# A graph network on one core: the edge stage's running maximum with the next edge's penalty, and counting's bank offsets from a table

**Trace summary.** How to read it: one execution, slowest core, us unless ns; L and a number is a source line. 1 busy time by engine, 2 the same in 40 slices (tenths; PEclk the granted TensorE clock), 3 DMA queues, 4 the chain that set the end, 5 groups by cost and what they waited for, 6 DMA issues and landing times. The chain is left out here.

```text
span 3236.7 us, 40212 instructions
## 1 busy us (share of the span) xinstructions
PE 1996.3 (62%) x6867; PEld 991.9 (31%) x6868; DVE 2362.5 (73%) x4532; ACT 1830.5 (57%) x2347; POOL 1057.7 (33%) x984
## 2 busy tenths in 40 slices
PE   3477676617777746754884666666666666661546
PEld 1122222213222222211223333333334443430536
DVE  3788888666999967876992777777777777775544
ACT  0155555515777734435882777777778777771010
POOL 1000000000010101101321777777777777773000
PEclk8666766655555559886995777777777777775778
DMA  2133333302555549952551555555555555551616
GB/s 80 37 121 121 121 124 119 136 11 81 202 202 202 206 188 360 372 210 94 211 202 40 155 162 164 163 166 161 171 170 168 164 167 162 164 160 55 232 62 227
DMA packets 288619, 511.07 MB, mean 158 GB/s; under 512 B 39166, under 2 KB 237646, under 8 KB 272518
## 3 DMA queue, kind: packets, MB, share of 16 engines
q1 hardware_dynamic: 254694, 415.04, 36.6%
q0 software_dynamic: 26688, 54.65, 7.1%
q10 hardware_dynamic: 7200, 40.96, 3.3%
HBM read 303.06 MB, written 209.91 MB: 158 GB/s over the span
## 5 line engine op out<-in xcount | busy, mean ns | idle before, releaser
L1767 POOL DMA_INDIRECT es_got<-w,es_idx x808 | 883.2, 1093 | 347.5 <-issue 343.6
L1364 PE MATMUL acc<-src_hot,dst_hot 128*128 128x401 f16 x1008 | 351.7, 468 | 147.2 <-DVE src_hot L1341 96.2
L1902 PE MATMUL en_pv<-en_sq,avg 128*128 128x512 f32 x202 | 199.8, 1091 | 372.4 <-ACT en_sq L2009 372.4
L802 PE MATMUL pd_dn<-hT,pd_lhs 66*128 66x512 f32 (+1 forms) x350 | 282.8, 989 | 104.7 <-DVE pd_m L858 94.5
L1341 DVE TENSOR_SCALAR src_hot<-iota,col_key 128x400 f16<-128x400 f16 x1008 | 321.3, 319 | 0.0
L1339 DVE TENSOR_SCALAR dst_hot<-iota_blk,row_key 128x128 f16<-128x128 f16 x1008 | 253.6, 252 | 81.0 <-PE acc L1364 80.5
L1393 ACT COPY cbuf<-acc 128x401 f32<-128x401 f32 x200 | 98.6, 493 | 225.8 <-PE acc L1364 211.7
L1364 PEld LDWEIGHTS acc<-src_hot,dst_hot 128*128 128x128 f16 x1008 | 102.0, 101 | 396.9 <-issue 392.6
L2037 ACT COPY es_rows<-es_rp 128x512 f32<-128x512 f32 x202 | 118.4, 586 | 172.2 <-PE es_rp L1884 171.0
L1965 DVE TENSOR_TENSOR es_lg<-es_dn,es_w2p 128x512 f32<-128x512 f32 x101 | 69.5, 688 | 199.3 <-PE es_w2p L1858 197.0
L1034 PE MATMUL ns_acc<-ns_w,ns_val 128*65 128x512 f32 (+1 forms) x350 | 158.9, 604 | 68.4 <-DVE ns_w L994 68.4
(11 more groups left out here) (494 smaller groups left out, 4770.9 us busy)
## 6 DMA issues: line engine op xcount, KB each, us to landing
rows<-es_rows SPq DMA_DIRECT2D x202, 256.0 KB, 2.7
counts_part<-cbuf SPq DMA_DIRECT2D x50, 800.0 KB, 3.7
pd_cnt<-counts_part SPq DMA_DIRECT2D x25, 1600.0 KB, 9.4
near<-pd_out SPq DMA_DIRECT2D x25, 1600.0 KB, 6.2
ns_near<-near SPq DMA_DIRECT2D x25, 1600.0 KB, 9.8
ns_cnt<-counts_part SPq DMA_DIRECT2D x25, 1600.0 KB, 6.7
ss_cnt<-counts_part SPq DMA_DIRECT2D x25, 1600.0 KB, 6.6
n_ct<-turned ACTq DMA_DIRECT2D x50, 800.0 KB, 6.1
```

Source lines behind the costliest of these rows:

```text
L802: nc.tensor.matmul(dn[:, i, 0:w], lhs[:, s, :], k["hT"][0:W66, 0, a:a + w], start=True, stop=True).then_inc(prods, 1)
L1364: last = nc.tensor.matmul(acc[:, bass.ds(banks[i], 1), 0:PART + 1], dst_hot[:, s, i, :], src_hot[:, s, i, 0:PART + 1], start=False, stop=F ...
L1767: pool.indirect_dma_start(got[:, s, t, half * 2 * F:(half + 1) * 2 * F], None, d["w23"], bass.IndirectOffsetOnAxis(ap=idx[:, s, half, t:t ...
L1902: nc.tensor.matmul(pv[:, :], avg[:, :], sq[:, :], start=True, stop=True).then_inc(var, 1)
```

**Starting point.**

| what | us |
|---|---|
| median of 3 runs | 3235.49 |
| the profiled execution | 3238.59 |
| its span, first to last instruction | 3236.7 |
| busy in it: PE / DVE / ACT / POOL | 1996.3 / 2362.5 / 1830.5 / 1057.7 |

**Task.**

```python
edge_index = jnp.stack([src, dst])
x = _layernorm(x + _L0_gnn_ref(x, L0_gnn_W, L0_gnn_c, edge_index), axis=-1)
x = _layernorm(x + _L1_gnn_ref(x, L1_gnn_W, L1_gnn_a, edge_index), axis=-1)
x = _layernorm(x + _L2_gnn_ref(src, dst, x, edge_attr_3, ...), axis=-1)
x = _layernorm(x + _L3_gnn_ref(x, edge_index, ...), axis=-1)
```

```python
logits = w1[target] - w2[source] + d          # d: a small network on the edge's three attributes
seg_max = jax.ops.segment_max(logits, target, num_segments=m)
e = jnp.exp(logits - seg_max[target])
denom = jax.ops.segment_sum(e, target, num_segments=m)
a = e / denom[target]
out = jax.ops.segment_sum(a * (w3[source] + d), target, num_segments=m)
```

**Modification.** In **counting** the packed word is given up. Two tables take its place: `newest`, the count of windows that must have been cleared, one integer for each batch, and `places`, the offset in elements of each item's bank in PSUM (512 times the window's number modulo 8), one integer for each item. PE loads one register from the first and eight from the second with each batch, without a check of their bounds, and uses each offset as it is. On DVE the packing goes, and two small instructions write the tables behind the mask that was there.

In the **edge stage** the scan takes the maximum first and adds the penalty of the next edge behind it, `m = max(m, lg) + pen_next`, so that a state that enters an edge already holds that edge's penalty. `pen` is loaded from one element further on, and `starts` gets one element more in each row (and is stored by four DMAs instead of one). One difference, `rise = lg - m_before`, gives both exponents: `e = min(rise, 0)`, and the decay is the exponential of `-max(rise, 0)`, whose sign ACT applies as its scale. The maximum itself is no longer in a tile, so SP stores the state `m_before` as `top_plane` and the logits as a second plane, `lg_plane`; DVE waits for both stores of two steps before, now ahead of line 1965. The wait for the last reader of `pen` goes, since the scan is the last. At the **end of edges** the logits at the seam are gathered too, and a maximum of the two is taken.

```diff
...
@@ -311,16 +311,9 @@
                 then(STT(out=last_w[:, :], in0=last_w[:, :], scalar=float(NW), in1=win1[0:1, :], op0=ALU.mult, op1=ALU.add))
                 then(TS(last_w[:, :], last_w[:, :], -1.0, None, ALU.add))
                 then(V.tensor_copy(banki[:, :], last_w[:, :]))
-                then(TS(top[:, :], banki[:, BATCH - 1:NITEM:BATCH], 3, None, ALU.arith_shift_right))
-                then(TS(top[:, :], top[:, :], 3 * BATCH, None, ALU.logical_shift_left))
-                then(TS(banki[:, :], banki[:, :], BATCH - 1, None, ALU.bitwise_and))
-                for i in range(2, BATCH):
-                    then(V.memset(octal[:, i:i + 1], float(8**i)))
-                then(V.tensor_copy(bankf[:, :, :].rearrange("p a b -> p (a b)"), banki[:, :]))
-                then(TT(bankf[:, :, :], bankf[:, :, :], octal[:, :].unsqueeze(1).to_broadcast([1, NBATCH, BATCH]), ALU.mult))
-                then(V.tensor_reduce(word[:, :], bankf[:, :, :], AX.X, ALU.add))
-                then(V.tensor_copy(k["batches"][:, :], word[:, :]))
-                then(TT(k["batches"][:, :], k["batches"][:, :], top[:, :], ALU.bitwise_or))
+                then(TS(k["newest"][:, :], last_w[:, BATCH - 1:NITEM:BATCH], 1.0, None, ALU.add))
+                then(TS(banki[:, :], banki[:, :], 2 * GW - 1, None, ALU.bitwise_and))
+                then(TS(k["places"][:, :], banki[:, :], BANK_BITS, None, ALU.logical_shift_left))
...
                 sp.wait_ge(flags, 1)
-                sp.dma_start(d["starts"].rearrange("h (p e) -> (h p) e", e=NT), starts[:, :]).then_inc(stored, 16)
+                for h in range(2):
+                    sp.dma_start(d["starts"][h, 0:EP // 2].rearrange("(p e) -> p e", e=NT),
+                                 starts[h * F:(h + 1) * F, :]).then_inc(stored, 16)
+                    sp.dma_start(d["starts"][h:h + 1, EP // 2:EP // 2 + 1], starts[0:1, 0:1]).then_inc(stored, 16)
...
                     for s in range(RING):
                         b = RING * h + s
-                        word = pe.value_load(k["batches"][0:1, bass.ds(b, 1)], min_val=0, max_val=2**31 - 1)
-                        banks = [(word >> 3 * i & 7).with_bounds(min_val=0, max_val=7) for i in range(BATCH)]
-                        newest = ((word >> 3 * BATCH << 3) + banks[BATCH - 1]).with_bounds(min_val=0, max_val=NW - 1)
-                        pe.wait_ge(cleared, newest + 1)
+                        newest = pe.value_load(k["newest"][0:1, bass.ds(b, 1)], min_val=1, max_val=NW)
+                        _, places = nc.values_load_multi_w_load_instructions(
+                            k["places"][0:1, bass.ds(BATCH * b, BATCH)], engines=(mybir.EngineType.PE,),
+                            min_val=0, max_val=7 * BANK,
+                            skip_runtime_bounds_check_because="written as BANK times (window & 7)")
+                        pe.wait_ge(cleared, newest)
                         for i in range(BATCH):
                             if i % 4 == 0:
                                 pe.wait_ge(hot, BATCH * b + i + 4)
-                            last = nc.tensor.matmul(acc[:, bass.ds(banks[i], 1), 0:PART + 1], dst_hot[:, s, i, :],
+                            last = nc.tensor.matmul(flat[:, bass.ds(places[i], PART + 1)], dst_hot[:, s, i, :],
                                                     src_hot[:, s, i, 0:PART + 1],
                                                     start=False, stop=False, skip_group_check=True)
                             if i == BATCH - 1:
...
-                                     d["starts"][half:half + 1, bass.ds(c * BANK, BANK)].to_broadcast([F, BANK]))\
+                                     d["starts"][half:half + 1, bass.ds(c * BANK + 1, BANK)].to_broadcast([F, BANK]))\
...
                         store_counts(h + s - 1, 1 - s)
+                    sp.wait_ge(lg_ready, c + 1)
+                    sp.sem_inc(passed, 1)
+                    sp.dma_start(d["lg_plane"][:, bass.ds(c * BANK, BANK)], lg[:, s, :]).then_inc(tops_stored[s], 16)
                     sp.wait_ge(max_ready, c + 1)
                     sp.sem_inc(passed, 1)
-                    sp.dma_start(d["top_plane"][:, bass.ds(c * BANK, BANK)], mx[:, s, 1:BANK + 1])\
+                    sp.dma_start(d["top_plane"][:, bass.ds(c * BANK, BANK)], mx[:, s, 0:BANK])\
                       .then_inc(tops_stored[s], 16)
                     if left >= 2:
-                        sp.wait_ge(pen_used, c + 1)
-                        sp.sem_inc(passed, 1)
                         load_penalty(h + 1, s)
...
                     dve.wait_ge(gathered[s], 16 * 2 * CT * h + 16 * 2 * CT)
+                    dve.wait_ge(tops_stored[s], 32 * h)
                     nc.vector.tensor_tensor(lg[:, s, :], dn[:, s, :], w2p[:, :], ALU.subtract).then_inc(lg_ready, 1)
...
 
                     dve.wait_ge(pen_loaded[s], 32 * h + 32)
-                    dve.wait_ge(tops_stored[s], 16 * h)
                     nc.vector.tensor_copy(mx[:, s, 0:1], mx[:, o, BANK:BANK + 1]).then_inc(carry, 1)
                     dve.wait_ge(lg_ready, c + 1)
-                    nc.vector.tensor_tensor_scan(mx[:, s, 1:BANK + 1], pen[:, s, :], lg[:, s, :],
-                                                 mx[:, o, BANK:BANK + 1], ALU.add, ALU.max).then_inc(max_ready, 1)
+                    nc.vector.tensor_tensor_scan(mx[:, s, 1:BANK + 1], lg[:, s, :], pen[:, s, :],
+                                                 mx[:, o, BANK:BANK + 1], ALU.max, ALU.add).then_inc(max_ready, 1)
                     dve.wait_ge(carry, c + 1)
                     dve.wait_ge(max_ready, c + 1)
 
-                    nc.vector.tensor_tensor(e[:, s, :], lg[:, s, :], mx[:, s, 1:BANK + 1], ALU.subtract).then_inc(e_in, 1)
-                    nc.vector.tensor_tensor(dec[:, s, :], pen[:, s, :], mx[:, s, 0:BANK], ALU.add).then_inc(pen_used, 1)
-                    dve.wait_ge(pen_used, c + 1)
-                    nc.vector.tensor_tensor(dec[:, s, :], dec[:, s, :], mx[:, s, 1:BANK + 1],
-                                            ALU.subtract).then_inc(dec_in, 1)
+                    nc.vector.tensor_tensor(dec[:, s, :], lg[:, s, :], mx[:, s, 0:BANK], ALU.subtract).then_inc(rise, 1)
+                    dve.wait_ge(rise, c + 1)
+                    nc.vector.tensor_scalar(e[:, s, :], dec[:, s, :], 0.0, None, ALU.min).then_inc(e_in, 1)
+                    dve.wait_ge(e_in, c + 1)
+                    nc.vector.tensor_scalar(dec[:, s, :], dec[:, s, :], 0.0, None, ALU.max).then_inc(dec_in, 1)
                     dve.wait_ge(e_ready, c + 1)
                     dve.wait_ge(v3_ready, c + 1)
                     nc.vector.tensor_tensor(ev[:, s, :], e[:, s, :], v3[:, s, :], ALU.mult).then_inc(ev_ready, 1)
...
-                    nc.scalar.activation(dec[:, s, :], dec[:, s, :], ACT.Exp).then_inc(dec_ready, 1)
+                    nc.scalar.activation(dec[:, s, :], dec[:, s, :], ACT.Exp, scale=-1.0).then_inc(dec_ready, 1)
...
                 sp.dma_start(tops[:, 1:3], d["top_plane"][:, EP // 2 - 2:EP // 2]).then_inc(loaded, 16)
+                sp.dma_start(lasts[:, 1:3], d["lg_plane"][:, EP // 2 - 2:EP // 2]).then_inc(loaded, 16)
...
-                dve.wait_ge(loaded, 32)
-                dve.wait_ge(top_got, 16)
+                dve.wait_ge(loaded, 48)
+                dve.wait_ge(top_got, 32)
+                then(TT(tops[:, :], tops[:, :], lasts[:, :], ALU.max))
                 then(TS(diag[:, 0, :], k["ident"][:, F:2 * F], tops[:, 0:1], None, ALU.mult))
                 then(TS(diag[:, 1, :], k["ident"][:, 0:F], tops[:, 2:3], None, ALU.mult), "diag")
...
                     if b == 4:
                         pool.wait_ge(dsem, steps["dve"]["spot"])
-                        pool.indirect_dma_start(tops[:, 0:1], None,
-                                                d["top_plane"].rearrange("p (e o) -> (p e) o", o=1),
-                                                bass.IndirectOffsetOnAxis(ap=spot[:, 0:1], axis=0)).then_inc(top_got, 16)
+                        for got_, plane_ in ((tops, "top_plane"), (lasts, "lg_plane")):
+                            pool.indirect_dma_start(got_[:, 0:1], None,
+                                                    d[plane_].rearrange("p (e o) -> (p e) o", o=1),
+                                                    bass.IndirectOffsetOnAxis(ap=spot[:, 0:1], axis=0)).then_inc(top_got, 16)
...
```

30 lines of the change are left out of this document (16 added, 14 removed).

**Estimate beforehand.** Counting was taken as bound by PE's sequencer, the edge stage by a chain through DVE, ACT and PE, with POOL close under. Counting -68, tables -3, edge stage -20, end of edges +1.3: -90 us, 3146 us; range 3110 to 3240.

**Effect.** New time over old: 0.9641, so faster.

The changed kernel took 3119.51 us in the median against 3235.49 us of the kernel before, run beside it; the ratio of the runs is 0.9641, 95% interval [0.9601, 0.9681]. The change is faster by 3.6%, inside the predicted range and 26 us under the forecast of 3146. The profiled execution took 3119.74 us with a span of 3117.9; the span fell by 118.8 us where the sum said 90.

What follows compares the result with a forecast made beforehand.

Steps and rivals of the forecast that it cites:

- The bound of counting before: Counting: register operations on PE's sequencer, about 0.10 us each, set the pace of the matmuls, 3.94 us a batch.
- What bounds counting after: Counting: DVE sets the pace, PE needing less; 3.4 us a batch taken, 68 us less.
- PE's term: Counting: PE's need after the change, 2.5 + 0.31 + 0.17 = 2.98 us a batch.
- DVE's term: Counting: DVE's need without its 80.5 us of waiting, 3.30 us a batch.
- the seven spacings of a batch: Counting: gaps between a batch's eight matmuls; six of seven fall from 0.32 to 0.125 us, minus 1.17.
- The sign that the forecast gave for being right: Counting: DVE without waits for PE, weight loads 0.13 to 0.34 us apart, a stage of some 430 us.
- The rivals on registers: Counting's eight-register load: half a trip per further register, about 3229 us, chance 0.10; a trip each, about 3514 us, 0.07.
- the slower rival: Counting: each register of the load pays a full trip, 6.3 us a batch, about 3514 us; chance 0.07.
- The forecast of -3: Tables: two DVE instructions replace thirteen small ones, so all behind moves up by 2.7 to 3.1 us.
- The chain: Edge stage: DVE, ACT and PE steps from subtraction to subtraction are the bound; shortens 0.3 us a step, 30 us.
- The mis-sized term: Edge stage: single-tensor passes hold POOL's gathers by 0 to 0.7 us a step, so 20 us less was taken, not 30.
- The rival that was built on full holds: Edge stage: POOL paces it, single-tensor passes holding gathers fully, stage 33 us longer, kernel 3199 us; chance 0.10.

Runs made afterwards that it cites:

- the counting part alone: Kernel before with only the bank-offset tables, two register loads a batch and short table chain: 3157.38 us, ratio 0.9746.
- the halved comparison: Changed kernel with DVE comparing only 200 of 400 columns: 3124.66 us, ratio 0.9644; together with one load of 27 registers per three batches: 3075.93 us, 0.9478.
- the rows of nine words: Changed kernel with one nine-register load a batch: rows 36 bytes apart 3241.2 us, ratio 0.9994; rows 48 bytes apart 3109.64 us, 0.9576.

**Why the prediction was right, and where it was not.**

*The bound of counting before* was read rightly. In its trace the first weight load of a batch follows the end of the word's load by 0.99 to 1.11 us in all 126 batches, however long DVE's comparisons had been done. Without the shifts and masks on PE's sequencer the stage is 80.6 us shorter; the counting part alone reproduces it, with 81 us for the kernel.

*What bounds counting after* was the wrong step, hidden by a near-coincidence. The forecast had PE at 2.98 and DVE at 3.30 us a batch. Measured, PE needs 3.31 and DVE 3.17. PE's term was too small because the load of eight was taken as one trip of 0.307 us: it is 0.592 in quiet (+0.28), and loads that take longer than in quiet add 0.16 + 0.34 = 0.50 for the two instead of 0.34 (+0.16); 2.98 + 0.28 + 0.16 = 3.42, 0.11 over the measured 3.31. The other terms come this close only on balance: the seven spacings of a batch, 7 x 0.125 = 0.88 us in the forecast, take 1.29 in the mean, and what is left of the sum came out 0.53 lower. DVE's term was too large: the 3.30 came from subtracting all of DVE's waiting from the stage, while its own batch is 3.17 in the median. That the stage came out near the forecast, 3.30 against 3.40, although another engine than the named one bounds it, is in part luck. The sign that the forecast gave for being right, a DVE that no longer waits for PE, appeared although PE was the bound: with two bounds 5% apart DVE hardly waits. Only the halved comparison told them apart.

*The rivals on registers.* Between one trip and a trip each lies the truth: (0.592 - 0.307)/7 = 0.04 us per further register, which fits one trip for four words of an aligned row. The point from which the slower rival decides, 0.14 us per further register, was nearer than it looked: by the rows of nine words, a table whose rows began off a multiple of 16 bytes would have paid an estimated 0.24. The Trainium skill ("Runtime: NRT & Kernel Launch", section "Instruction fetch mechanics") gives about 200 ns for each register even in bulk, for loads from HBM; the unaligned rows here come near it with 0.24 us a word, the aligned ones do not.

*Tables.* The forecast of -3 did not come in this profile. Two rows of the timeline after, to be held against the earlier trace rows:

```profile
95.93 0.35 DVE L318 CAST drops<-tps 1x200 int32<-1x200 f32 x1
...
97.59 1.21 DVE L321 COPY item_src<-tps 128x1008 f32<-128x1008 f32 x1 [1.31 <-PE tps L225]
```

DVE reached the copy of the drops 0.9 us earlier, but then waited for the picking matmuls, which the forecast had left at 94.09: they began at 69.93 instead of 68.32 and ended at 97.48, at a granted clock of 0.87 instead of 0.94. The first counting matmul starts 0.6 us later than before. Over the kernels of this study with the short tables it starts between 135.0 and 142.3 us, so a term of 3 us can't be told from the spread.

*Edge stage.* The chain came as costed: the second exponential starts 4.53 us behind the subtraction instead of 4.84 (means over 60 steps), 0.31 where 0.31 was worked out. The mis-sized term is POOL. Of the 30 us that the chain gives, 10 were taken off for single-tensor passes that hold gathers. They hardly do where the gathers fall: of the 100 issued in the first of them, all of which ran through the second as well, 96 took 1.015 us, 0.07 above the median, and the four issued latest 0.945. And all that the gathers take beyond 0.945 us fell from 1.2 to 0.82 us a step, where 1.1 to 1.05 was forecast for the two-tensor passes: the first pass on `dec`, which had held a gather by 0.21 us a step, gave way to that 0.07, and the scan of the sums, which had held another by 0.15, now meets nearly none. So the 30 us came whole. The other 10 (0.40 a step instead of 0.31) lie behind the exponentials: the two variance matmuls start 0.83 us apart instead of 0.93, at a granted clock of 0.77 instead of 0.74. Why the clock is a little higher is not shown.

The Trainium skill ("SBUF — State Buffer", section "SBUF: two separate sides") names two kinds of DVE instruction that keep GpSimd from the shared port: passes in a mode of two ports and, against a GpSimd operation that reads SBUF, those with two inputs in SBUF. The second kind agrees with the holds here (the gather at 2292.09 ended 0.74 us behind the scan). Of the first next to nothing is seen: whether these single-tensor passes run in such a mode the trace doesn't tell, and no gather was issued at the start of one, but the 100 gathers ran through the second pass without a hold. The rival that was built on full holds, +33 us, did not come.

*The second plane and the gather at the end.* The stores cost nothing to be seen: the DMA engines went from 0.57 to 0.65 in the edge stage and the step fell all the same. The forecast's +1.3 us behind the edges can't be told: from the last subtraction to the end of the span it is 316.2 us before, 321.8 after, and between 317 and 323 in the other runs. Nor can the -4.6 between the two stages: that stretch takes 1138 to 1154 us over all runs.

**What to carry to other kernels.**

Where waits name each of two engines for the other, look at the queue of the engine that issues register loads and address arithmetic: the profile puts a sequencer's own time down to the last semaphore. When a bound is removed, measure what is left by cutting the next suspect alone and together with the other, since two bounds a few per cent apart look like one. Load registers in one instruction from rows that begin on a multiple of 16 bytes, and before moving PE's work off one chain, ask which wait it stands ahead of if the granted clock falls.

**What the runs showed of the hardware that was not expected.**

A load of one register took 0.298 us, of eight 0.592, of nine 0.853 from a row that begins on a multiple of 16 bytes and 2.17 from any other, of 27 at least 2.34. A trip for each 16 bytes of an aligned row, and for each word of any other, comes near all of these, least so at 27 (2.03 worked out); the trips themselves are not in the trace. With full DMA engines the same loads take up to three times as long: 0.98 us for one register, 1.88 for eight.

In counting, PE's granted clock was 0.65 with matmuls 0.32 us apart (PE busy for 354 of 507 us) and 0.88 with the same matmuls closer together in their batches (busy for 233 of 418). POOL stops for 2.5 to 4.1 us after every 112 gathers of the edge stage, before the change and after it.
